# All eight units' key tiles folded on GpSimd in self-attention, with new orders of the work, and a cross-attention that reads a turned context

## What was changed

In self-attention `FOLDED` goes from 6 to 8: GpSimd adds the key tiles of every unit, unit 6 at the end of its step and unit 7 at the start of the next. GpSimd waits for the normalised z before it goes on to fold unit 0. VectorE normalises ahead of the reciprocals, `round_v`'s copy on GpSimd comes after the addition of the bias, and TensorE has the four base matmuls in one group and a new order of sums, weighing and output projection. In cross-attention the host lays the context out turned (features x 77), the DMA brings it in like that, and ScalarE and VectorE split it straight from SBUF; the transposes on TensorE and their waits are gone. `turn_z` waits for one placement of v fewer, VectorE normalises one `quantise` earlier, and the sums are issued in two runs.

```diff
--- before.py
+++ after.py
@@ -254,7 +254,7 @@
 
     UNITS, HU = H // 2, 2
     PAIRS = UNITS // 2
-    FOLDED = 6
+    FOLDED = 8
 
     XRING = 4
     ROWS = N * TT
@@ -415,7 +415,7 @@
                                 moving = folded[:, 2 * pair + c // 2, c % 2, cols] if 2 * pair < FOLDED else e[:, j % 2, 2 * pair + c // 2, c % 2, tt, cols]
                                 ins = nc.tensor.matmul(sums_ps[32 * c:32 * c + 32, 0:QH], sum_sel[:, pair, half, :], moving,
                                                        start=pair == 0 and tt == 0 and half == 0,
-                                                       stop=pair == PAIRS - 1 and tt == TT - 1 and half == 1)
+                                                       stop=pair == PAIRS - 1 and half == 1)
                     ins.then_inc(s["sums_done"], 1)
 
                 def spread(t, j, u):
@@ -428,16 +428,17 @@
                                                    r_split[:, j % 2, :], start=True, stop=True)
                     ins.then_inc(s["spread_done"], 1)
 
+                def weigh_base(t, j):
+                    hold(pe, s["o_lo_out"], t)
+                    pe.wait_ge(s["v_flat_out"], t + 1)
+                    for m in range(KT):
+                        for tt in range(TT):
+                            nc.tensor.matmul(o_ps[:, m, :], v_flat[:, j % 4, tt, m * P:(m + 1) * P], minus_base[:],
+                                             start=m == 0 and tt == 0, stop=False, skip_group_check=True)
+
                 def weigh(t, j, pair):
                     if pair == 0:
-                        hold(pe, s["o_lo_out"], t)
                         pe.wait_ge(s["v16_out"], 2 * (t + 1))
-                        pe.wait_ge(s["v_flat_out"], t + 1)
-                    if pair % 2 == 0:
-                        m = pair // 2
-                        for tt in range(TT):
-                            nc.tensor.matmul(o_ps[:, m, :], v_flat[:, j % 4, tt, m * P:(m + 1) * P], minus_base[:],
-                                             start=tt == 0, stop=False, skip_group_check=True)
                     pe.wait_ge(s["p16_out"], UNITS * t + 2 * pair + 2)
                     for tt in range(TT):
                         for c in range(4):
@@ -525,38 +526,37 @@
                         project_v(t + 1, j + 1, 0)
                     if cur:
                         scores(t, j, 4)
+                        sums(t, j, 0)
                     if quant:
                         spread(t - 1, j - 1, 2)
                     if prep:
                         project_v(t + 1, j + 1, 1)
                     if cur:
-                        sums(t, j, 0)
                         scores(t, j, 5)
                     if turned:
                         turn_z(t + 2, j + 2)
                     if quant:
                         spread(t - 1, j - 1, 3)
+                        weigh_base(t - 1, j - 1)
                         weigh(t - 1, j - 1, 0)
                     if cur:
+                        sums(t, j, 1)
                         scores(t, j, 6)
                     if quant:
                         spread(t - 1, j - 1, 4)
-                    if cur:
-                        sums(t, j, 1)
+                    if done:
+                        project_o(t - 2, j - 2, 0)
                     if quant:
                         spread(t - 1, j - 1, 5)
-                    if done:
-                        project_o(t - 2, j - 2, 0)
                     if cur:
                         scores(t, j, 7)
+                        sums(t, j, 2)
+                    if quant:
+                        weigh(t - 1, j - 1, 1)
                     if done:
                         project_o(t - 2, j - 2, 1)
                     if quant:
                         spread(t - 1, j - 1, 6)
-                    if cur:
-                        sums(t, j, 2)
-                    if quant:
-                        weigh(t - 1, j - 1, 1)
                         spread(t - 1, j - 1, 7)
                 run(pe, emit)
 
@@ -709,13 +709,13 @@
                     turned, prep, quant, done = real(t + 2), real(t + 1), real(t - 1), real(t - 2)
                     if real(t - 3):
                         residual(t - 3, j - 3)
+                    if turned:
+                        normalise(t + 2, j + 2)
                     if quant:
                         reciprocals(t - 1, j - 1)
                     if done:
                         quantise(t - 2, j - 2, 6)
                         quantise(t - 2, j - 2, 7)
-                    if turned:
-                        normalise(t + 2, j + 2)
                     if quant:
                         quantise(t - 1, j - 1, 0)
                         quantise(t - 1, j - 1, 1)
@@ -764,21 +764,28 @@
 
                 def emit(t, j):
                     turned, prep, cur, quant = real(t + 2), real(t + 1), real(t), real(t - 1)
+                    if quant:
+                        fold(t - 1, j - 1, 7)
                     if turned:
                         pool.wait_ge(s["var_out"], t + 3)
                         hold(pool, s["z_out"], t + 2)
                         nc.gpsimd.tensor_tensor(rstd[:], var_eps[:], half_power[:], ALU.pow).then_inc(s["rstd_out"], 1)
+                        pool.wait_ge(s["z_out"], t + 3)
+                    if cur:
+                        fold(t, j, 0)
                     if quant:
                         split_reciprocals(t - 1, j - 1)
                     if cur:
-                        for u in range(6):
+                        for u in range(1, 6):
                             fold(t, j, u)
                     if prep:
-                        flat_v(t + 1, j + 1)
                         pool.wait_ge(x_in[(t + 1) % 2], 8 * (t + 1 - (t + 1) % 2) + 16)
                         hold(pool, s["y_out"], t - 2)
                         slot = (t + 1) % XRING
                         nc.gpsimd.tensor_tensor(xb[:, slot], xs[:, slot], bo_wide[:], ALU.add).then_inc(s["xb_out"], 1)
+                        flat_v(t + 1, j + 1)
+                    if cur:
+                        fold(t, j, 6)
                 run(pool, emit)
 
 
@@ -820,7 +827,7 @@
         q_mul, k_mul, v_mul, o_mul, inv_q, inv_k, inv_v, score_mul = (sc.sb(n, [P, 1]) for n in (
             "q_mul", "k_mul", "v_mul", "o_mul", "inv_q", "inv_k", "inv_v", "score_mul"))
 
-        ctx = sc.sb("ctx", [M, 2, D])
+        ctx = sc.sb("ctx", [P, 2, KT, M])
         x_ring = sc.sb("x_ring", [P, XR, TT * D])
         moments = sc.sb("moments", [P, TT, 6])
         mean_var = sc.sb("mean_var", [P, 2, TT, 2])
@@ -856,11 +863,9 @@
 
         windows_ps = [bank[:].rearrange("p a n -> p (a n)").rearrange("p (q m c) -> p q m c", q=4, m=KT) for bank in proj_ps]
 
-        ct_ps = sums_ps[:, 0:KT * M].rearrange("p (k c) -> p k c", k=KT)
-
         s = {n: sc.sem(n) for n in (
             "consts_in", "setup", "setup_pool", "x_in0", "x_in1", "c_in0", "c_in1", "moments_out", "mean_out", "var_out", "rstd_out",
-            "z_out", "xb_out", "ct_done", "ct_hi_out", "ct_lo_out", "zt_done", "zt_hi_out", "zt_lo_out", "q_done", "k_done", "v_done",
+            "z_out", "xb_out", "ct_hi_out", "ct_lo_out", "zt_done", "zt_hi_out", "zt_lo_out", "q_done", "k_done", "v_done",
             "q8_out", "k8_out", "v8_out", "q16_out", "k16_out", "k_blocks_out", "v16_out", "repeat_done", "v_blocks_out",
             "scores_done", "exp_out", "sums_done", "recip_out", "piece_a_out", "rest_a_out", "piece_b_out", "r_split_out",
             "spread_done", "p16_out", "weighted", "o_hi_out", "o_lo_out", "wo_done", "y_out", "x2_saved0", "x2_saved1", "x2_saved2", "x2_saved3")}
@@ -917,12 +922,12 @@
                 def load(t, j):
                     hold(sp, s["z_out"], t - 1)
                     nc.sync.nop(nofuse=True)
-                    hold(sp, s["ct_done"], t - 1)
+                    hold(sp, s["ct_lo_out"], t - 1)
                     nc.sync.nop(nofuse=True)
                     hold(sp, x2_saved[t % 4], 16 * ((t - XR) // 4 + 1))
                     nc.sync.nop(nofuse=True)
                     sp.dma_start(x_ring[:, t % XR, :].rearrange("p (t d) -> p t d", t=TT), token_rows(x1, t)).then_inc(x_in[j % 2], 16)
-                    sp.dma_start(ctx[:, j % 2], context[t]).then_inc(c_in[j % 2], 16)
+                    sp.dma_start(ctx[:, j % 2], context[t].rearrange("(k p) m -> p k m", p=P)).then_inc(c_in[j % 2], 16)
 
                 def emit(t, j):
                     if real(t + 3):
@@ -942,19 +947,11 @@
 
                 def turn_z(t, j):
                     pe.wait_ge(s["z_out"], t + 1)
-                    hold(pe, s["v_blocks_out"], REPS * t)
+                    hold(pe, s["v_blocks_out"], REPS * t - 1)
                     for k in range(KT):
                         for tt in range(TT):
                             ins = nc.tensor.transpose(zt_ps[:, k, tt * P:(tt + 1) * P], z[:, j % 2, tt, k * P:(k + 1) * P], ident[:])
```

(23 more changed lines are left out.)

## What the kernel has to compute

```python
def _fq(x, delta, zp, n_bits):
    xi = _round_ste(x / delta) + zp
    xq = jnp.clip(xi, 0.0, 2.0 ** n_bits - 1.0)
    return (xq - zp) * delta

def _attn(x, ctx, wq, wk, wv, wo, bo, dq, dk, dv, dw):
    ...
    q = (x @ wq).reshape(b, n, H, DH).transpose(0, 2, 1, 3)
    k = (ctx @ wk).reshape(b, m, H, DH).transpose(0, 2, 1, 3)
    v = (ctx @ wv).reshape(b, m, H, DH).transpose(0, 2, 1, 3)
    sim = jnp.einsum('bhid,bhjd->bhij', _fq(q, dq, 128.0, 8), _fq(k, dk, 128.0, 8)) * SCALE
    attn = jax.nn.softmax(sim, axis=-1)
    out = jnp.einsum('bhij,bhjd->bhid', _fq(attn, dw, 0.0, 8), _fq(v, dv, 128.0, 8))
    out = out.transpose(0, 2, 1, 3).reshape(b, n, D)
    return out @ wo + bo
h1 = _ln(x, ln1_g, ln1_b)
x = _attn(h1, h1, ...) + x
h2 = _ln(x, ln2_g, ln2_b)
x = _attn(h2, context, ...) + x
h3 = _ln(x, ln3_g, ln3_b)
...
```

## Where the time went without the edit

| what | value |
|---|---|
| median of 3 runs | 3329.96 us (3329.7 to 3330.07) |
| profiled execution | 3330.27 us, span 3328.3 us |
| busy in the whole span | PE 3083.3 us (93%), DVE 2494.4 (75%), ACT 2027.7 (61%), POOL 1538.7 (46%) |
| four self-attention steps, 936 to 1000 us | PE 63.13 us of 64, DVE 62.20, ACT 54.88, POOL 48.68; granted clock 1.00 |
| in cross-attention, 1294 to 1358 us | PE 61.27 us of 64, DVE 51.62, ACT 41.53, POOL 38.29; granted clock 1.00 |
| one step | self-attention 16.0 us, cross-attention 10.9 us |

### Its profile

One profiled execution on the slowest core, in us unless ns is written; L12 is line 12 of the kernel. 1 busy time (PEld: TensorE's weight loads), 2 busy tenths in 40 slices (PEclk: granted clock), 3 DMA queues, 4 the chain that ended last, 5 costly groups with the idle time before them and its releaser, 6 DMA issues. The chain is left out here.

```text
span 3328.3 us, 86510 instructions
## 1 busy us (share of the span) xinstructions
PE 3083.3 (93%) x32844; PEld 2121.2 (64%) x32844; DVE 2494.4 (75%) x4971; ACT 2027.7 (61%) x3683; POOL 1538.7 (46%) x1843
## 2 busy tenths in 40 slices
PE   4999999999999499999999479999999999999996
PEld 3666666666665277777777446666666666666665
DVE  4999999999998478787887456666666666666653
ACT  3888888888887266666666024555555555555543
POOL 4777777777776265555655012222222222222211
PEclk9999999999999699999999689999999999999996
DMA  1111111111110111111111110000000000000000
GB/s 51 35 36 34 34 34 37 37 34 34 34 38 20 55 56 54 60 53 60 60 53 52 57 48 22 32 26 30 28 30 30 30 30 30 30 30 30 17 16 26
DMA packets 81501, 125.08 MB, mean 38 GB/s; under 512 B 16482, under 2 KB 31426, under 8 KB 80706
## 3 DMA queue, kind: packets, MB, share of 16 engines
q1 hardware_dynamic: 81090, 119.56, 10.9%
HBM read 69.19 MB, written 50.33 MB: 36 GB/s over the span
## 5 line engine op out<-in xcount | busy, mean ns | idle before, releaser
L569 ACT ACTIVATE a_e<-a_scores_ps,a_score_mul 128x1024 f32<-128x1024 f32 x512 | 575.0, 1123 | 152.9 <-PE a_scores_ps L400 139.9
L681 DVE TENSOR_TENSOR a_p<-a_e,a_spread_ps 128x1024 uint8<-128x1024 f32 x512 | 598.2, 1211 | 21.8 <-PE a_spread_ps L427 14.6
L757 POOL TENSOR_TENSOR a_folded<-a_e 128x512 f32<-128x512 f32 x384 | 484.1, 1289 | 4.7 <-ACT a_e L569 3.6
L1805 DVE SCALAR_TENSOR_TENSOR ff_u<-ff_a_ps,ff_bias_a,ff_gate 128x512 f32<-128x512 f32 x256 | 191.2, 747 | 335.1 <-PE ff_a_ps L242 240.1
L1746 ACT ACTIVATE ff_gate<-ff_g_ps,ff_bias_g 128x512 f32<-128x512 f32 x256 | 175.6, 686 | 429.8 <-PE ff_g_ps L242 427.5
L1099 ACT ACTIVATE a_e<-a_scores_ps,a_score_mul 128x512 f32<-128x512 f32 x320 | 215.0, 692 | 134.0 <-PE a_scores_ps L1009 133.9
L1213 DVE TENSOR_TENSOR a_p<-a_e,a_spread_ps 128x512 uint8<-128x512 f32 x320 | 213.5, 685 | 93.8 <-PE a_spread_ps L1031 93.7
L242 PE MATMUL ff_out_ps<-ff_w_hi,ff_u_hi 128*128 128x256 f16 x1024 | 280.4, 274 | 0.0
L242 PE MATMUL ff_out_ps<-ff_w_lo,ff_u_hi 128*128 128x256 f16 x1024 | 280.1, 274 | 0.0
L242 PE MATMUL ff_out_ps<-ff_w_hi,ff_u_lo 128*128 128x256 f16 x1024 | 280.1, 274 | 0.0
L2047 POOL TENSOR_TENSOR ff_rstd<-ff_var_eps,l_half_power 128x4 f32<-128x4 f32 x32 | 32.3, 1009 | 441.2 <-DVE ff_var_eps L1791 441.2
(11 more groups left out here) (320 smaller groups left out, 8675.4 us busy)
## 6 DMA issues: line engine op xcount, KB each, us to landing
a_xs<-x_dram SPq DMA_DIRECT2D x64, 256.0 KB, 2.8
x<-a_y SPq DMA_DIRECT2D x64, 256.0 KB, 2.6
a_x_ring<-x SPq DMA_DIRECT2D x64, 256.0 KB, 2.7
x<-a_x_ring SPq DMA_DIRECT2D x64, 256.0 KB, 2.7
ff_x<-x SPq DMA_DIRECT2D x32, 512.0 KB, 3.7
out_dram<-ff_z_wide SPq DMA_DIRECT2D x32, 512.0 KB, 2.8
a_ctx<-ctx_dram SPq DMA_DIRECT2D x64, 77.0 KB
ff_ctx<-ctx_dram SPq DMA_DIRECT2D x32, 154.0 KB
```

Of the source, the lines that this page charges most:

```text
L569: nc.scalar.activation(e[:, j % 2, u], scores_ps, ACT.Exp, scale=score_mul[:, 0:1]).then_inc(s["exp_out"], 1)
L681: nc.vector.tensor_tensor(p_bytes[u], e[:, j % 2, u], spread_ps[u % 2][:].unsqueeze(2).to_broadcast([P, HU, TT, N]), ALU.mult).then_inc(s[ ...
L757: nc.gpsimd.tensor_tensor(folded[:, u], e[:, j % 2, u, :, 0], e[:, j % 2, u, :, 1], ALU.add).then_inc(s["fold_out"], 1)
L1805: nc.vector.scalar_tensor_tensor(out=u[:, f % 2], in0=a_ps[f % 2][:], scalar=bias_a[:, f:f + 1], in1=gate[:, f % 2], op0=ALU.add, op1=ALU. ...
```

## On the chip

Faster: a run takes 1.5% less time than it did.

| what | before | after |
|---|---|---|
| median | 3330.02 us (3329.7 to 3332.07, 4 runs) | 3280.87 us (3279.97 to 3281.86, 4 runs) |
| ratio | | 0.9851, 95% interval 0.9834 to 0.9868 |
| span of the profiled execution | 3328.3 us | 3278.7 us |
| setup of cross-attention begins (memset of `half_power`) | 1121.2 us | 1121.1 us |
| one step of self-attention | 16.0 us | 15.94 us |

The kernel is 49 us faster. The last three lines of the table say where: cross-attention's setup begins at the same time in both kernels, so the self-attention stage takes as long as before, although VectorE has about 1 us less to do in each of its steps. Everything is won in cross-attention, 0.81 us a step. In what follows the length of a step is the distance between two `r_split` instructions on GpSimd; it is the same in nearly all steps of a stage.

The account below looks back on a forecast made before the run. The prediction took GpSimd to become self-attention's pace and TensorE to have paced cross-attention. From 3330 us it subtracted 3 us for self-attention and 45 us for cross-attention, giving 3282 us, between 3256 and 3312.

Parts of the forecast that it names:

- TensorE paced cross-attention: Cross-attention: TensorE, with real stalls, sets the step of 10.9 us; savings together about 0.7 us a step.
- the turning of the context: Cross-attention, TensorE: turning the context costs 0.25 us in each of 40 steps.
- sums in two runs save one or two gaps of 0.2 us: Cross-attention, TensorE: sums in two runs instead of four lose one or two gaps of 0.2 us.
- a turn of z that waits for less: Cross-attention: the 0.6 us wait ahead of turning z needs one placement of v, not both, saving about 0.35 us a step.
- the wait for the split reciprocals shrinks: Cross-attention: this 0.4 us wait shrinks as GpSimd's additions and key blocks start earlier, following z; no saving of its own given.
- 0.7 us a step and 45 us: Cross-attention: the forecast total saving for a step, and over 64 steps.
- GpSimd becomes the pace: Self-attention: GpSimd's work and waits fill 15.7 to 16.0 us; step put at 15.95 us, minus 3 us over the stage.
- The slow case: Self-attention: closed ring gives 16.8 us steps, 51 us more; cross-attention returns only 25 us, 3356 us; chance of slower 0.09.
- GpSimd's wait for z: Self-attention: GpSimd waits some 0.9 us a step for normalising, part of its 15.7 to 16.0 us.

Follow-up runs that it names:

- the orders alone: Kernel before with cross-attention's sums in two runs, turn_z waiting for one placement fewer and normalise ahead of the third quantise, context still turned on TensorE: 3289.77 us, ratio 0.9878.

## Looking back

### Why the prediction's time came true, and which of its steps did not

The prediction was 3282 us with a range of 3256 to 3312, faster with a chance of 0.86, and 3280.87 us was measured, 0.985 of the time before. Its sum came out right; its account of cross-attention did not.

**The main cause.** The whole net gain lies in cross-attention: with only that part of the change, and self-attention as it was, the kernel took 3281.1 us. There a step had been paced by a closed ring of three engines with no slack: GpSimd splits the reciprocals, TensorE spreads them for VectorE, VectorE quantises, computes the low part of the output and only then normalises, GpSimd adds the bias once z is there, writes the key blocks and comes back to the split. Once around the ring took 10.94 us, the whole step. Normalising ahead of the third quantise, in 1.15 us in which VectorE sat idle, opens it. With that one move alone the kernel took 3287.8 us, and a step went to 10.27 us. Against the 3331.4 us of the kernel before, measured beside it, that is 43.6 of the 50.3 us that the whole cross-attention part brought.

**That TensorE paced cross-attention, so that work taken from it is worth its length: wrong.** This is the step that failed. The prediction took TensorE, busy 61.27 us of 64, for the limit, priced the turning of the context at 0.25 us a step (16 us in all) and added the gaps of the sums. With the transposes alone removed the kernel took 3329.15 us, a ratio of 0.9996 (0.9987 to 1.0005), and a step still took 10.94 to 10.95 us; TensorE only waited longer for the split reciprocals, 21.7 us in some 40 steps instead of 15.6. TensorE became the limit only when the ring was open: with the normalise moved alone it was busy 64.00 us of 64, with seven gaps of 0.2 us a step between its weight loads and, but for one of 0.3 us in 43 steps, no longer one. Only then do the transposes and their waits count, for 0.14 us a step: 10.27 us with the orders alone, 10.13 with the turned context too.

**That sums in two runs save one or two gaps of 0.2 us, and a turn of z that waits for less 0.35 us: wrong as separate terms.** With the normalise moved alone, and with all three orders together, a step takes the same 10.27 us. The gaps ahead of the sums did fall, by 0.42 us a step, but a wait of 0.37 us for the last exponential took their place. The wait ahead of turning z did fall by 0.38 us, as forecast, but the moved normalise alone brings it to the same 0.20 us. These savings can't be added to that of the normalise.

**That the wait for the split reciprocals shrinks, because GpSimd's additions and key blocks follow z and start earlier: right, and the heart of it.** It fell from 15.6 to 1.5 us in some 40 steps. The prediction listed it last, as a wait of 0.4 us without a saving of its own, and didn't see that it closes the ring. The wait looked small on TensorE because TensorE reached it only just ahead of GpSimd.

**The size.** 0.7 us a step and 45 us were forecast for cross-attention; 0.81 us and 49 to 50 us came. The agreement is luck: the terms with a figure (0.25, 0.35 and 0.2 to 0.4 us) add up to 0.8 to 1.0 us, before anything for the reciprocals, and 0.7 was put down for all four without a reason. None of the three brought what it was priced at, and the move that brought 0.67 us a step stood behind the one term that had no figure.

**Self-attention: the mechanism right, the 3 us not.** The forecast was that GpSimd becomes the pace and keeps what the others save, 15.95 us a step and 3 us less in all. A step takes 15.94 us, and GpSimd's timeline has one idle time that counts in it, the 0.85 us for z. The steps saved 0.06 us each, some 4 us in 64, but the filling of the pipeline gave back 1.4 us (GpSimd's second split starts at 89.67 us instead of 88.30) and the draining 2.4 (its last split is at 1079.99 us instead of 1082.42, the last residual at 1098.60 instead of 1098.63). So the stage brought nothing although VectorE's load fell by 1 us a step. That GpSimd is the limit was shown by giving it less: with six of eight units folded and every new order kept, the kernel took 3265.8 us, 15 us less than the kernel after, although TensorE has the more work, and a step took 15.75 us. So folding the last two units costs 15 us, and the new orders around it bring as much (3281.1 us with the old self-attention, 3265.8 with the new orders and six folds). Which of the orders does it was not tried.

The slow case that the prediction named, a closed ring of normalise, fold, split reciprocals and spread with a step of 16.8 us, did not come about.

**GpSimd's wait for z: rightly priced.** It was put at 0.9 us and is 0.85. With this wait taken out the normalise and a fold meet, z takes 1.69 us instead of 0.74, the reciprocals behind it are late, and the kernel took 3317.5 us with steps of 16.60 us.

**What stays open.** Which chain sets the 10.13 us of cross-attention and the 15.75 us of self-attention with six folds was not tried. The sums' order and `turn_z`'s wait were not run alone, so what either would have brought by itself is open too. The first sums stood ahead of the third spread, inside the ring, for 0.36 us of it (1402.87 to 1403.23 us), and the new order moves them behind it; by that it alone might have shortened the ring somewhat.

### What to carry to other kernels

An engine that is 95% busy need not be the limit. Look for a ring: follow one instruction back over its releasers and over its engine's order until the same instruction of the step before comes up. If the links add up to the step without a gap, only work inside the ring counts, and the cheapest cure is to move an instruction out of its way, into an idle time on the same engine. Several cures of one ring aren't added up: one opens it, and the rest brings what the next limit leaves. An engine with a lot of idle time, such as GpSimd here with a quarter of the step, is free only until its own work and waits fill the step; then each further piece is paid in full, even where it halves the work of another.

### What the runs showed of the hardware

VectorE's fp32 normalise from SBUF to SBUF (128x256, one tensor input) and GpSimd's fold of two fp32 tensors (128x512) hold each other up. A half of the normalise takes 411 ns where GpSimd waits, and in the kernel before, beside the folds, 958 ns on average. In the kernel after with GpSimd's wait taken out, the two halves took 1.69 us together, 0.95 us more, the slowest single half 1479 ns, while the fold went from 1.27 to 1.34 us. The Trainium skill's page "SBUF — State Buffer", section "Who interferes with whom", says that VectorE in a 2-port mode and GpSimd share one pair of ports as a lock, and that whichever comes first keeps it for its whole instruction. The trace agrees, though no row shows the mode in which the normalise ran: nearly all of the delay fell on z, 0.95 us against 0.07 us on the fold, and z's slowest half is longer than a free one by 1.07 us, most of a fold of 1.27 us.

Other VectorE work went on beside the folds as before: a quantise, which reads PSUM, took 1211 ns before and 1209 ns after, with a third more folds in the step, and a half of the moments, which read SBUF, 414 and 412 ns. One small instruction from SBUF to SBUF did change: `var_eps` (128x2) took 170 ns where GpSimd was idle, and 370 ns in the kernel after, where unit 7's fold runs beside it.

Bringing the context in turned makes 308-byte runs of it, and the packets under 512 B went from 16482 to 33186. It landed in 2.6 us (3.5 at most), and no engine's idle time is put down to it.
